# Own step orders for VectorE and ScalarE in a fused MoE and window attention kernel, with the rotary step split in two

**Trace summary.** The page is one execution under the profiler, slowest core; times in us unless marked ns, Lnnn a source line. Parts: engine busy times, 40 slices in busy tenths (PEclk is TensorE's granted clock), DMA queues, the critical chain, the costliest instruction groups (busy, mean ns, idle before and its releaser), DMA issues.

```text
span 1997.3 us, 28040 instructions
## 1 busy us (share of the span) xinstructions
PE 1787.0 (89%) x8544; PEld 1025.2 (51%) x8546; DVE 1066.5 (53%) x2877; ACT 907.1 (45%) x2177; POOL 177.5 (9%) x289
## 2 busy tenths in 40 slices
PE   7657999678989999989899999898999998999987
PEld 3236887454545545545455445454554554555542
DVE  5662332356575556455755564557555646556541
ACT  2102332255555545445556454455464545564632
POOL 4114331120020002000200020002000000000000
PEclk9758998789999999999999999999999999999998
DMA  6713442110000011000100110000000000000000
GB/s 188 274 45 111 121 120 78 58 32 11 1 32 1 1 32 32 22 13 1 32 1 1 32 32 22 13 1 32 1 1 32 11 22 1 1 1 1 1 21 11
DMA packets 58933, 72.19 MB, mean 36 GB/s; under 512 B 16596, under 2 KB 44712, under 8 KB 58664
## 3 DMA queue, kind: packets, MB, share of 16 engines
q1 hardware_dynamic: 49912, 58.64, 9.0%
q0 software_dynamic: 5376, 10.76, 2.1%
q10 hardware_dynamic: 3504, 1.06, 0.2%
HBM read 50.51 MB, written 19.92 MB: 35 GB/s over the span
## 4 chain that ended last, share of the span: by engine, by line
PE 63%; issue 8%; DVE 7%; ACT 4%; DVEq 0%; ACTq 0%; another core or an unknown queue 0%; DMA 0%; POOL 0%; POOLq 0%
PE pj L1403 15%; PE pj L1315 15%; PE pj L1409 8%; PE sc L1338 5%; PE ob L1364 5%; PE pt L1349 4%; PE pj L1381 3%; PE pj L1323 2%; PE pj L1305 2%; DVE ssum L1593 1%; ACT prob L1473 1%; PE pj L1373 1%; ACT qksq L1449 1%; DVE x1tok L1574 1%; PE pj L1391 1%
## 5 line engine op out<-in xcount | busy, mean ns | idle before, releaser
L1473 ACT ACTIVATE prob<-prob,nm 128x256 f32<-128x256 f32 (+1 forms) x512 | 240.3, 472 | 330.7 <-DVE nm L1616 330.7
L1315 PE MATMUL pj<-wqkv,xT 128*128 128x512 f32 x768 | 349.8, 605 | 0.7 <-issue 0.7
L1403 PE MATMUL pj<-xsq,w 128*128 128x512 f32 (+1 forms) x704 | 317.8, 600 | 4.8 <-DVE xsq L1656 2.9
L1315 PEld LDWEIGHTS pj<-wqkv,xT 128*128 128x128 f32 x768 | 143.7, 192 | 177.7 <-issue 176.2
L1403 PEld LDWEIGHTS pj<-xsq,w 128*128 128x128 f32 (+1 forms) x704 | 127.4, 188 | 155.8 <-issue 150.1
L1616 DVE CUSTOM_DVE_ANT_0 prob<-sc,mask 128x256 f32<-128x256 f32 (+1 forms) x512 | 170.4, 386 | 58.1 <-issue 56.2
L1409 PE MATMUL pj<-hid,w 128*128 128x512 f32 (+2 forms) x384 | 176.5, 601 | 0.8 <-DVE hid L1665 0.8
L1364 PE MATMUL ob<-pT,vv 128*64 128x128 f32 x1792 | 124.9, 285 | 48.5 <-DVE pT L1226 41.6
L1584 DVE TENSOR_TENSOR direct<-qkraw,tabs 128x1024 f32<-128x1024 f32 x64 | 78.3, 1224 | 156.0 <-ACT qkraw L1444 156.0
L1349 PE MATMUL pt<-ident,prob 128*128 128x128 f32 x896 | 144.1, 291 | 11.6 <-DVE pT L1226 5.9
L1349 PEld LDWEIGHTS pt<-ident,prob 128*128 128x128 f32 x896 | 109.4, 148 | 82.0 <-issue 66.1
(11 more groups left out here) (274 smaller groups left out, 2252.5 us busy)
## 6 DMA issues: line engine op xcount, KB each, us to landing
w1x<-w_folded SPq DMA_DIRECT2D x72, 128.0 KB
slots_y<-yt SPq DMA_DIRECT2D x36, 256.0 KB
x1tok<-in_x_dram SPq DMA_DIRECT2D x10, 512.0 KB, 6.0
w1m<-in_L_ffn_w_dram SPq DMA_DIRECT2D x8, 512.0 KB, 4.9
w2m<-in_L_ffn_w_dram SPq DMA_DIRECT2D x8, 512.0 KB, 7.4
x_after_moe<-x1tok SPq DMA_DIRECT2D x8, 512.0 KB
x1out<-x_after_moe SPq DMA_DIRECT2D x8, 512.0 KB
out_dram<-x1out SPq DMA_DIRECT2D x8, 512.0 KB, 2.9
```

Of the source, the lines that this page charges most:

```text
L1315: mm = pe.matmul(o[:, :], xs(s, c, w * P, P), wqkv[:, l, c, k * INNER:(k + 1) * INNER], start=(c == 0), stop=(c == DC - 1))
L1403: mm = pe.matmul(o[0:P if j == NJ - 1 else HJ[j], :], cols, h[:, c, :], start=(c == 0), stop=(c == DC - 1))
L1473: ins = a.activation(prob[:, g % 4, hh, 0:n], prob[:, g % 4, hh, 0:n], ACT.Exp, bias=nm[:, g % 4, hh:hh + 1], scale=-1.0, accum_out=rs[:, ...
```

**Old kernel.**

- median of 3 runs: 1983.73 us
- profiled execution, its own time: 1999.04 us
- span of its trace: 1997.3 us
- TensorE matmul busy: 1787.0 us (89%)
- VectorE busy: 1066.5 us (53%)
- ScalarE busy: 907.1 us (45%)
- mean granted TensorE clock: 0.947 of full speed
- x1tok fetch, issue to landing (median): 6.0 us

**Task.**

```
x = x + moe_ffn(cond(x))                  # router softmax, top 2 of 8 experts, silu
x = x + two_layers(quaternion_rotate(x))
layer:  h = shift_token(x); q, k, v = split(h @ wqkv)      # 8 heads of 64
        q, k = rotary(l2norm(q) * qs, l2norm(k) * ks)
        o = softmax(mask(8 q k^T)) v       # windows of 128, each sees itself and the one before
        x = x + o @ wo
        h = layernorm(shift_token(x)) @ w1 + b1;  a, g = split(h)
        x = x + (a * gelu(g)) @ w2 + b2
```

**Modification.**

1. The rotary step is two on VectorE: `rope` keeps the products, and a new step `square_sum` has the sum of squares, the addition and the floor. No instruction is added or taken away.
2. VectorE and ScalarE no longer walk the list in its order: each sorts it by position plus an offset by kind (`own_order`), within `first`, `body` and `last` separately. TensorE, POOL and SP keep the list's order.
3. All tables are new: ORDERS, FFN_AT, TAIL_AT, LOAD_AT.

```diff
 ORDERS = [line.split() for line in """
-    score:0 qkv rope norm score:1 turn_p:0 turn_p:1 turn turn_p:2 turn_p:3 rr pv:0 turn_r pv:1 fin
-    score:0 qkv score:1 rope turn_p:0 norm turn_p:1 rr turn_p:2 turn turn_p:3 turn_r pv:0 pv:1 fin
-    score:0 qkv rope score:1 turn_p:0 turn_p:1 norm rr turn_p:2 turn_p:3 turn turn_r pv:0 pv:1 fin
-    score:0 qkv rope turn_p:0 turn_p:1 norm score:1 pv:0 rr turn turn_p:2 turn_p:3 turn_r pv:1 fin
+    qkv rope score:0 square_sum turn_p:0 score:1 norm rr turn_p:1 turn_p:2 turn turn_p:3 turn_r pv:0 pv:1 fin
+    score:0 qkv rope score:1 turn_p:0 square_sum turn_p:1 rr norm turn_p:2 turn_p:3 turn_r turn pv:0 pv:1 fin
+    score:0 qkv rope score:1 square_sum turn_p:0 rr norm turn_p:1 turn_p:2 turn_r turn_p:3 turn pv:0 pv:1 fin
+    score:0 score:1 qkv rr rope turn_p:0 square_sum turn_p:1 turn_p:2 turn_p:3 norm pv:0 pv:1 turn_r fin turn
 """.strip().split("\n")]
...
-FFN_AT = [3, 6, 9, 14, 14, 20, 20, 21, 23, 23, 23, 27, 27, 27, 31, 31, 31, 33, 37]
-TAIL_AT = [4, 25, 33]
-LOAD_AT = [32, 32, 33, 37]
+FFN_AT = [4, 8, 12, 17, 17, 20, 20, 23, 26, 26, 28, 28, 33, 33, 33, 33, 35, 41, 49]
+TAIL_AT = [18, 47, 60]
+LOAD_AT = [8, 17, 26, 40]
+
+VECTOR_LATER = dict(down=-2, fin=-3, hnorm=-2, mean=-2, out=-3, rr=1, score=-1, square_sum=-1, turn_p=-1, value=-1, var=-3, wo=-1)
+SCALAR_LATER = dict(gate=1, gelu=6, load=1, mean=2, qkv=3, score=4, turn=1, var=3)
+
+def own_order(steps, later):
+
+    at = sorted(range(len(steps)), key=lambda n: (n + later.get(steps[n]["kind"], 0), n))
+    return [steps[n] for n in at]
...
+            def walk(eng, one, later):
+                for st in own_order(first, later):
                     one(st, 0)
                 with eng.Fori(0, ITER - 1) as i:
-                    for st in body:
+                    for st in own_order(body, later):
                         one(st, i)
-                for st in last:
+                for st in own_order(last, later):
                     one(st, ITER - 1)
...
+                        elif kind == "square_sum":
+                            win = st["win"]
                             v.wait_ge(squared, at(win, i, WIN, 1, 1))
                             v.tensor_reduce(ss[:, :], qksq[:, :].rearrange("p (h d) -> p h d", h=2 * H), AX.X, ALU.add
                                             ).then_inc(summed, 1)
```

More of the change, by code:

```diff
@@ L75, in window_start @@
 def window_start(s, l, w):
-    return [dict(kind=kind, s=s, l=l, w=w) for kind in ("qkv", "rope", "norm", "turn")]
+    return [dict(kind=kind, s=s, l=l, w=w) for kind in ("qkv", "rope", "square_sum", "norm", "turn")]
 ORDERS = [line.split() for line in """
-    score:0 qkv rope norm score:1 turn_p:0 turn_p:1 turn turn_p:2 turn_p:3 rr pv:0 turn_r pv:1 fin
-    score:0 qkv score:1 rope turn_p:0 norm turn_p:1 rr turn_p:2 turn turn_p:3 turn_r pv:0 pv:1 fin
-    score:0 qkv rope score:1 turn_p:0 turn_p:1 norm rr turn_p:2 turn_p:3 turn turn_r pv:0 pv:1 fin
-    score:0 qkv rope turn_p:0 turn_p:1 norm score:1 pv:0 rr turn turn_p:2 turn_p:3 turn_r pv:1 fin
+    qkv rope score:0 square_sum turn_p:0 score:1 norm rr turn_p:1 turn_p:2 turn turn_p:3 turn_r pv:0 pv:1 fin
+    score:0 qkv rope score:1 turn_p:0 square_sum turn_p:1 rr norm turn_p:2 turn_p:3 turn_r turn pv:0 pv:1 fin
+    score:0 qkv rope score:1 square_sum turn_p:0 rr norm turn_p:1 turn_p:2 turn_r turn_p:3 turn pv:0 pv:1 fin
+    score:0 score:1 qkv rr rope turn_p:0 square_sum turn_p:1 turn_p:2 turn_p:3 norm pv:0 pv:1 turn_r fin turn
 """.strip().split("\n")]
@@ L97, in attention_steps @@
             kind, _, g = name.rstrip("'").partition(":")
-            if kind in ("qkv", "rope", "norm", "turn"):
+            if kind in ("qkv", "rope", "square_sum", "norm", "turn"):
                 if kind in following:
@@ L175, in number @@
         st["use"] = c.take("use", USES.get(kind, 0))
-        if kind in ("qkv", "rope", "norm", "turn", "turn_r", "rr", "fin"):
+        if kind in ("qkv", "rope", "square_sum", "norm", "turn", "turn_r", "rr", "fin"):
             st["win"] = c.take("win_" + kind, 1)
@@ L1208, in xs @@
                 return xT[s][:, c, 1 - c + t0:1 - c + t0 + n]
-            def walk(eng, one):
-                for st in first:
+            def walk(eng, one, later):
+                for st in own_order(first, later):
                     one(st, 0)
                 with eng.Fori(0, ITER - 1) as i:
-                    for st in body:
+                    for st in own_order(body, later):
                         one(st, i)
-                for st in last:
+                for st in own_order(last, later):
                     one(st, ITER - 1)
@@ L1420, in one @@
                                 mm.then_inc(proj_full, 1)
-                    walk(pe, one)
+                    walk(pe, one, {})
                 @block.scalar
@@ L1510, in one @@
                             a.preload_act_table_set("natural_log_exp_and_others")
-                    walk(a, one)
+                    walk(a, one, SCALAR_LATER)
                 @block.gpsimd
@@ L1546, in one @@
                                 ).then_inc(picked, 16)
-                    walk(pool, one)
+                    walk(pool, one, {})
                 @block.vector
@@ L1678, in one @@
                                                 ).then_inc(proj_taken[(u + w_) % NP], 1)
-                    walk(v, one)
+                    walk(v, one, VECTOR_LATER)
 def rotary_tables():
```

**Estimate beforehand.** TensorE's gaps, set by other engines' queue order, bound the kernel. 45 + 22 + 4 + 10 (first section) - 3 - 5 = 73 us off 1999.0, scaled to 1911 us; own range 1886 to 1928, with rivals 1884 to 1950.

**Effect.** Faster: a run takes 3.9% less time than it did.

The changed kernel takes 1906.26 us (median of 4 runs, 1902.86 to 1908.65) where the kernel before takes 1983.76 us beside it: a ratio of 0.9606, interval 0.9594 to 0.9619, which is 3.9% or 77.5 us less. Forecast were 1911 us and a range of 1884 to 1950. The profiled execution took 1908.04 us, with a span of 1906.3.

What follows compares the result with a forecast made beforehand.

Steps and rivals of the forecast that it cites:

- What bounds it: TensorE, busy nine tenths of the span: only its gaps, left by other engines' queue order, can move the end.
- The seam: Transition between two of 16 sections: TensorE loses 2.4 us instead of 5.4, 45 us saved over 15, bounds 0 to 81.
- The walk: Stepping the new orders through all engines from qkv's end with measured durations; it put turn's end at 7.4 us.
- rival (a): Clock still falls at every transition between sections: 25 us less saved, 1936 us; chance 0.17.
- Mean and variance: From wo.1's end to var's end: loss 1.1 us instead of 2.6, 22 us saved over 15, bounds 0 and 39.
- Rival (b): Head-of-queue waits return elsewhere on VectorE, as at window 1's turn_p:0 copy; half the saving goes, 1947 us; chance 0.09.
- rival (c): ScalarE late for gelu; a 5.7 us backlog at gate.5 cancels the saving, 8 gives 2018 us; chance 0.08.
- Pick: Eight mix instructions, 3.25 us at a section's head, end about when rope's input is there under qkv; 4 us saved.
- Out and load: Output and load moved into window 3: costs about 0.5 us each, 7 times, 3 us in all.
- The two jumps of the loop: The loop's jump back, 3.7 us almost without an instruction, twice: stays as it was, nothing saved.
- the costs: Losses set against the gains: 3 us for output and load, 5 us for hops between engines.

Runs made afterwards that it cites:

- run 5: Changed kernel with the split undone: VectorE sums the squares right behind the products, tables and offsets kept; 1997.73 us, ratio 1.007 to the kernel before.
- run 6: Kernel before with the rotary step split and window 3's turn_p:0 copy ahead of the sum of squares, nothing else; 1993.6 us, ratio 1.0051.
- run 7: Kernel before with the rotary step split and only window 3's row of ORDERS as in the changed kernel; 1970.85 us, ratio 0.9926.
- run 8: Changed kernel with VectorE's norm product ahead of turn_p:2's copy in window 3; 1944.8 us, ratio 0.9797 to the kernel before.
- Run 3: Changed kernel with VectorE's offsets cut to wo=-1 and rr=1, so var's addition stands behind score:0's masks; 1941.45 us, ratio 0.9789 to the kernel before.
- Run 9: Changed kernel with gelu later on ScalarE (offset 10 for 6); 1981.49 us, ratio 0.9984 to the kernel before.
- run 4: Changed kernel with var and hnorm one place earlier in the list, ahead of the next window's score:0; 1930.23 us, ratio 0.9725 to the kernel before.
- runs 2: Changed kernel with VectorE's offsets empty and ScalarE's kept; 1943.66 us, ratio 0.9791 to the kernel before.
- run 1: Changed kernel with both offset tables empty, every engine walking the new list in its order; 2105.92 us, ratio 1.0617 to the kernel before.
- run 10: Changed kernel with all four copies of transposed probabilities in window 3 on ScalarE; 1898.95 us, ratio 0.9571 to the kernel before.
- run 11: Changed kernel with all four window 3 probability copies on ScalarE, which also squares q and k before copying v; 1893.92 us, ratio 0.9556 to the kernel before.

**Why the prediction was right.**

**What bounds it.** TensorE's order and the heads of the other queues did set the time; the terms and the trace agree within 3 us each.

**The seam.** The walk gave turn at 7.4 us behind qkv's end, the trace has the qkv behind it at 7.56. The walk was right in order but shared its two waits otherwise: 1.2 and 1.2 forecast, 1.2 and 0.82 measured. The norm product ends 6.3 us behind qkv's end, as walked, and turn follows turn_r without a wait; it ends 0.2 later than walked, since pv:1 and turn_r take 1.09 and 0.58 us there and not 0.95 and 0.44. What I costed at nothing, the exponentials of score:1 ahead of the qkv copies on ScalarE, did cost nothing: rope's products start 1.0 before qkv ends (1282.33 against 1283.3), as walked from before's rows. Runs 5, 6 and 7 show that the 42 us are not due to one edit: the early copy alone gives nothing, the new row with it 14 us, and the rest needs FFN work and qkv placed as cover. The prediction's picture of the old seam was in part wrong here: it took the late copy for the cause, and by the chain shown at run 6 the norm product was the bound, copy or no copy. Its walk is right all the same, since it followed both.

**The clock, rival (a).** Forecast was that it stays, and the granted clock is 1.00 in the seam. The Trainium skill (TensorE: Matmul & The Clock Gate, A second HAM failure mode: psum-queue depth-cycling) says that many short idles between groups of matmuls can bring the clock down as a long one does, and by that the time would have been 1936 us. This trace does not bear it out (and the prediction's evidence for (a) was overstated: in the kernel before the clock fell behind 13 of the 15 seam waits and stayed at 1.00 behind those at 1148.78 and 1251.13): two waits of 1.22 and 0.82 us with about 2 us of matmuls between, in every seam, never brought it down, and run 8, with the second at 2.74, did at 10 of 14 seams. How the rule would do with many more idles in a row no run here shows.

**Mean and variance.** 1.3 saved where 1.5 were forecast. By the prediction's own account the work in the stretch is 4.6 and the score group's 1.06, so 1.3 of the 7.0 us are lost: 0.67 at var, the rest around mean, which follows wo.1 by 1.56 (1306.47 against 1304.91). I had named only the wait at var. Run 3 shows how narrow this was: the term stands only because VectorE adds up the squares ahead of the masks, a step that the walk took from the new order without pricing it, and it is worth 35 us. Rival (b) was thus close by, though at another step than the one I named: the table of waits has none on L1333, and on L1359 only those of the seams, so VectorE's turn_p:0 in window 1 costs TensorE nothing.

**The slower side, rival (c).** Right about where the danger lay. Run 9 brings it about with four places and lands at 1981. Its size was off: I had a backlog of 5.7 us on ScalarE, 4.9 of it a wait of TensorE's, as the point where nothing is left, and a wait of 3.4 us was enough, since the lower clock behind it comes on top: 75 us over 15 sections are 5.0 each.

**Pick, out, load, jump.** Pick 5.7 against 4, as the mixing lies wholly under qkv (1291.29 to 1294.54, qkv from 1290.90). Out and load cost 0.3 a section instead of 0.5. The two jumps of the loop give about 2 us together, which I had at 0, nearly all of it at the first; how much a jump costs goes with whether and how long the clock is lower behind it, so this may be chance.

**What was missed.** The change is less a sum of parts than the prediction has it. Without own orders it is 121 us slower than before, without the split 13 slower, without VectorE's exchange at var a little over half its gain is left. My terms were those of the whole, read off one walk through all of the new order, and this is why their sum was right; a sum of what each edit brings alone (runs 6 and 7: none and 14) would have been far below. That the terms' errors nearly cancel is luck: the gains at the seam and at mean and var were 5.5 us too large, those at pick and jump 3.7 too small and the costs 4 too large. And the forecast's own range of 1886 to 1928 does not come from the bounds of its terms, as the prediction says: those bounds (0 to 81, 0 to 39, 4 to 14) give 1855 to 1984, so it was a judgement.

**What to carry to other kernels.**

When an engine that is idle half the time holds up the bound one, look for what stands at the head of its queue, and walk the whole new order past every engine before pricing an edit: moving one late step to the front only makes the next late (run 6), and the gain comes when the bound engine has other work beside the chain (run 7 against the change). One small instruction behind four others can cost nearly 2% (run 3) if the same section runs 15 times. A long wait in the table of waits is no price: what TensorE would wait for next may end only a little later. And price a wait with the clock behind it: of the waits of 2.17 us about half brought the lower clock with them here, of those from 2.7 us on most, up to 1.7 us more each, and more behind the longest.

**What was not expected of the hardware.**

- **How short an idle brings the clock down.** By length of TensorE's wait in otherwise dense work, over the runs: 0.67, 0.82, 1.2 and 1.56 us (the last in run 7, 14 times), never, though in the thinner last section of the changed kernel 0.68 follows a wait of 1.66 at 1837.69; 1.7 to 1.8 (run 4), 2 of 15; 2.17 (runs 2 and 3), 8 and 6 of 15; 2.74 (run 8), 10 of 14; 2.8, in the kernel before, 13 of 15; 3.1 (run 1), 11 of 13; 3.0 to 3.2 (run 6), 15 of 15; 3.3 to 3.4 (run 9), 12 of 14; 3.8 to 4.0 (run 5), 15 of 15; 5.3 (run 1), 13 of 13. So there is no edge at one length: the same wait of 2.17 us at the same step left the clock at 1.00 at 1330.9 and at 0.52 at 1422.2. Nor does a wait of 3 us bring it down each time: behind the loop's two jumps TensorE stood for 3.1 and 2.6 us in run 10, with 1.00 behind both, and for 2.6 and 3.0 us in run 11, with 0.56 and 0.50 over the 3.4 us behind them. What tells those apart stays open.
- **How long it stays down.** Behind one wait the granted clock was at half for 3.4 us or for twice that, in the seams of run 8 and at the jumps of the changed kernel (3.4 us at 818.4, 6.8 at 1197.3).
